# Twelve products of zeros around the turning of the second batch's tokens, in a mixture-of-experts and attention kernel

## The diff under test

`keep_warm` is called twice more, for six products each: ahead of the turning of the second batch's tokens and behind it. The products go to bank 1, which holds nothing at that time. Their operands are zeros set at the start, so they wait for nothing of their own, and nothing reads their result.

```diff
     WARM = 9
+    WARM_TOKENS, WARM_KEYS = 6, 6
...
             keys(0, bank[0])
             values_made(0, bank[2])
+            keep_warm(WARM_TOKENS, bank[1])
             tokensT(1, bank[3])
+            keep_warm(WARM_KEYS, bank[1])
 
             def scores(p, b, i):
```

## The computation

```python
x = x + moe(x, cond)                       # 8 experts, top 2, one shared expert
xn = layernorm(x, g_in)
q = (xn @ Wq).reshape(b, n, 16, 64) * 64 ** -0.5
k, v = split(xn @ Wkv)                     # one head for all 16 query heads
sim = where(masked, -max, einsum('bhid,bjd->bhij', q, with_null(k)) + bias)
out = einsum('bhij,bjd->bhid', softmax(sim), with_null(v)) @ Wo
x = x + layernorm(out, g_out)
```

## Baseline

| | |
|---|---|
| time, median of 3 | 218.51 us (216.71 to 219.71) |
| profiled execution: its own time, span | 218.94 us, 217.2 us |
| mean granted TensorE clock over the span | 0.95 |
| TensorE busy | 202.7 us (93%), 1254 products |
| VectorE busy | 172.8 us (80%) |
| ScalarE busy | 132.4 us (61%) |
| GpSimd busy | 60.0 us (28%) |
| chain that ended last, by engine | PE 75%, DVE 10%, DMA 4%, issue 4%, ACT 2% |

### Profiler output for the unedited kernel

One profiled execution on the slowest core, in us unless ns is written; L12 is line 12 of the kernel. 1 busy time (PEld: TensorE's weight loads), 2 busy tenths in 40 slices (PEclk: granted clock), 3 DMA queues, 4 the chain that ended last, 5 costly groups with the idle time before them and its releaser, 6 DMA issues.

```text
span 217.2 us, 4139 instructions
## 1 busy us (share of the span) xinstructions
PE 202.7 (93%) x1254; PEld 150.6 (69%) x1254; DVE 172.8 (80%) x501; ACT 132.4 (61%) x372; POOL 60.0 (28%) x153
## 2 busy tenths in 40 slices
PE   7997999859999999999999999999999999999950
PEld 3675799749865877768587776858677685867630
DVE  5898669876698879688887969888796988878585
ACT  2633410516695868777786877778587777857400
POOL 6480002710133313230531323053132205200111
PEclk9969999965599999999999999999999999999995
DMA  5759400000001045018105501810451171010003
GB/s 142 213 117 368 154 5 0 3 0 2 0 0 56 4 125 191 28 57 236 53 6 129 190 25 50 245 54 5 119 177 51 56 237 54 5 48 25 29 9 88
DMA packets 20536, 18.22 MB, mean 84 GB/s; under 512 B 6042, under 2 KB 16419, under 8 KB 20515
## 3 DMA queue, kind: packets, MB, share of 16 engines
q1 hardware_dynamic: 19986, 17.70, 27.4%
q10 hardware_dynamic: 528, 0.26, 0.4%
HBM read 17.19 MB, written 0.77 MB: 83 GB/s over the span
## 4 chain that ended last, share of the span: by engine, by line
PE 75%; DVE 10%; DMA 4%; issue 4%; ACT 2%; SPq 1%; POOL 1%; POOLq 0%; DVEq 0%; ACTq 0%
PE bank L875 59%; PE bank L1058 15%; DMA gate_sb<-L_cond_w_gate_dram 2%; DMA inv_wide<-inv_dram 1%; DVE hidden L624 1%; DMA inv_dram<-inv_rows 1%; POOL rstd L389 1%; ACT hidden L558 1%; DVE score L648 1%; DVE headsT L808 1%; DVE q_both L719 1%; POOLq L60 0%; DVE stats L691 0%; DVE x_sb L831 0%; PE bank L1000 0%
## 5 line engine op out<-in xcount | busy, mean ns | idle before, releaser
L558 ACT ACTIVATE hidden<-neg_s,neg_max 128x512 f32<-128x512 f32 (+3 forms) x128 | 70.7, 554 | 27.5 <-DVE neg_max L785 27.2
L785 DVE CUSTOM_DVE_ANT_0 neg_s<-bank,bias_sb,neg_null_now 128x512 f32<-128x512 f32 (+3 forms) x128 | 66.4, 548 | 22.4 <-PE bank L875 21.7
L1058 PE MATMUL bank<-ident,hidden 128*128 128x128 f32 x320 | 49.1, 277 | 0.2 <-ACT hidden L558 0.2
L875 PE MATMUL bank<-k_hi,q_both 128*128 128x512 f32 (+3 forms) x128 | 47.4, 375 | 1.3 <-DVE k_lo L731 1.3
L875 PE MATMUL bank<-probsT,v_sb 128*64 128x512 f32 (+3 forms) x256 | 44.6, 451 | 0.0
L875 PEld LDWEIGHTS bank<-k_hi,q_both 128*128 128x128 f32 x128 | 25.2, 197 | 22.5 <-issue 13.0
L875 PE MATMUL bank<-k_lo,q_one 65*128 65x512 f32 (+3 forms) x128 | 39.1, 335 | 0.0
L1058 PEld LDWEIGHTS bank<-ident,hidden 128*128 128x128 f32 x320 | 36.7, 142 | 3.2 <-ACT hidden L558 0.5
L263 ACT ACTIVATE probsT<-bank 128x512 f32<-128x512 f32 x40 | 23.7, 594 | 11.8 <-PE bank L1058 11.4
L265 DVE COPY probsT<-bank 128x512 f32<-128x512 f32 x40 | 27.4, 685 | 1.4 <-PE bank L1058 1.4
L875 PEld LDWEIGHTS bank<-k_lo,q_one 65*128 65x128 f32 x128 | 25.5, 199 | 1.0 <-issue 0.2
(11 more groups left out here) (153 smaller groups left out, 257.1 us busy)
## 6 DMA issues: line engine op xcount, KB each, us to landing
bias_sb<-fside_16xSxS_dram SPq DMA_DIRECT2D x8, 512.0 KB, 5.3
inv_wide<-inv_dram SPq DMA_DIRECT2D x30, 128.0 KB, 2.9
bias_sb<-fside_16xSxS_dram SPq DMA_DIRECT2D x8, 384.0 KB, 4.5
bias_sb<-fside_16xSxS_dram SPq DMA_DIRECT2D x8, 256.0 KB, 3.9
bias_sb<-fside_16xSxS_dram SPq DMA_DIRECT2D x8, 128.0 KB, 3.0
wq_sb<-L_cond_Wq_dram SPq DMA_DIRECT2D x1, 512.0 KB, 3.5
wo_sb<-L_cond_Wo_dram SPq DMA_DIRECT2D x1, 512.0 KB, 9.1
out_dram<-x_sb SPq DMA_DIRECT2D x4, 128.0 KB, 1.8
```

Of the source, the lines that this page charges most:

```text
L558: nc.scalar.activation(probs[:, b, h, at_t[t]:at_t[t] + w], neg_s[:, (b + i) % 2, off:off + w], ACT.Exp, bias=neg_max[:, b, h * QT + t:h * ...
L785: nc.vector.tensor_tensor_reduce(out=neg_s[:, (b + i) % 2, off:off + w], in0=S_BANK[(b + i) % 2][:, off:off + w], in1=bias_sb[:, par, h, a ...
L875: return nc.tensor.matmul(o, a, b, start=start, stop=stop, skip_group_check=loose)
L1058: last = nc.tensor.transpose(T_BANK[(b + i) % 2][:, cols(c)], probs[:, b, h, at:at + P], ident[:])
```

## Expected

Half-clock TensorE, busy for all of 47 to 58 us, was taken to bound the kernel there; 5.0 us gained, less about 1 for handovers and 0.2 for overrun, stated as 3.9 net: 218.5 - 3.9 = 214.6 us, range 212.6 to 217.4.

## On the chip

Faster: a run takes 1.6% less time than it did.

| | before | after |
|---|---|---|
| median | 218.71 us (216.71 to 219.71) | 215.39 us (214.95 to 215.79) |
| ratio | | 0.9842, 95% interval 0.9806 to 0.9877 |
| profiled execution: own time, span | 218.94, 217.2 us | 215.30, 213.6 us |
| mean granted clock | 0.95 | 0.985 |
| TensorE busy | 202.7 us | 200.9 us |

In a second measurement the same two kernels took 219.27 and 215.21 us, ratio 0.9808 (0.9789 to 0.9827). Medians here are over all executions and ratios over the undisturbed ones, so the two can differ slightly (one of thirteen executions of the kernel before, at 320.92 us, is out of that second ratio). TensorE executes twelve products more and is busy 1.8 us less.

A forecast was written before the change was run, and what follows sets the result against it.

The forecast's parts named there:

- the fast clock saves 5.0 us of busy time: From 47 to 58 us: TensorE's 11.0 busy us at half clock shrink to about 6.0, a gain of 5.0.
- about 1 us comes back in handovers to VectorE and ScalarE: Behind the sped-up stretch: two further handovers to ScalarE and VectorE, with the second batch's low-half tokens, give back about 1 us.
- The low half of the second batch's tokens: VectorE began it at 48.67 us and could begin at about 48.0; the second batch's keys still need it.
- The net gain: Whole kernel: net gain 3.9 us, from 218.5 to 214.6 us.
- the second block may overrun its wait by 0.2 us: Wait for the keys' low half, 1.28 us: six products take about 1.4 us, overrunning by at most 0.2.
- zero products might cost 0.39 us each, as the nine at the start: Both waits: each six would take 2.35 us, overrun by 0.8 and 1.1, leaving a gain near 2 and 216.5 us.
- the clock falls later, with half of the gain lost: Between 47 and 55 us: TensorE, now fast, waits so much that the clock falls later, giving back about half.
- the clock falls near 45 us all the same and the kernel ends at 219.8 us: Strongest way to end slower: second six run at half clock, 2.6 us against a 1.28 wait; about 219.8 us.

The follow-up runs named there:

- the second block alone: Changed kernel with only the six products behind the turning kept: 216.06 us against 219.16 before, ratio 0.9839; measured again 216.76 against 219.27, ratio 0.9869.
- the first alone: Changed kernel with only the six products ahead of the turning kept: median 218.52 us against 219.16 before, ratio 0.9887 (0.9822 to 0.9952).

## Afterwards

### Why the prediction was right

**The main cause.** The change makes the kernel 1.6 to 1.9% faster (218.71 to 215.39 us in one measurement, 219.27 to 215.21 in another) because it keeps TensorE at 2.4 GHz through a stage that it crossed at 1.2 GHz before. From 46.7 to 58.8 us the kernel before was at a granted clock of 0.50 and TensorE was its limit, busy for all 12.02 us; after the change the clock there is 1.00 and the stage takes 8.26 us. With twelve zero products of 8 columns in each place, instead of six of 512, the order of the work is the same but the clock fell to 0.50 all the same, and nothing was gained: 219.89 us against 219.16. So it is the clock that pays. It stayed up with the wide products and fell with the narrow ones, twelve or thirty-six of them.

**That the fast clock saves 5.0 us of busy time: right in size, in part by luck.** The prediction shrank 11.0 us to 6.0, by the factor 0.55. The stage that gained was 12.02 us long and shrank to 7.07, by the factor 0.59. The saving, 4.95 us, fits because a base that was too short met a factor that was too low.

**That about 1 us comes back in handovers to VectorE and ScalarE: right.** The new waits sum to 1.19 us, chiefly 0.45 for VectorE behind the first scores and 0.73 for ScalarE ahead of the second batch's scores. The low half of the second batch's tokens, forecast to start at about 48.0 us, started at 48.02. TensorE is still busy for 7.07 of the stage's 8.26 us; the rest is now these two waits.

**The net gain.** The prediction's own terms, 5.0 less 1 less 0.2, give 3.8 and not the 3.9 that it states, a slip of no weight. The stage gained 3.76 us. The medians gained 3.3 and 4.1, so the forecast of 3.9 lies between them.

**That the second block may overrun its wait by 0.2 us: it did not.** The second six took 1.46 us, and the first scores started 0.06 us behind the low half of the keys, before and after. The forecast set the products against the wait of 1.28 us as it stood; but the turning ahead of that wait had become shorter at full clock (0.65 us against 0.76), and from its start to the first scores it is 2.05 us in both kernels.

**That zero products might cost 0.39 us each, as the nine at the start: refuted.** They cost 0.24. The nine at the start took 3.53 us in the kernel before and up to 4.02 in the other traces, and with the second block alone, where the granted clock was 0.50, the zeros ran 0.43 us apart. The clock column reads 1.00 over the first microseconds of every trace here. It can't be right there: the eight products that turn the input `x` at about 5 us, the same in every kernel, take from 1.04 to 1.91 us from trace to trace. So the nine most likely ran for the most part at half clock, and a row from the start of a trace is a poor price for full clock.

**That the clock falls later, with half of the gain lost: it did not happen with both blocks, but it did with the first alone.** In the trace of that kernel the clock was at full speed at 45 us, fell at about 49.6 and was half until past 56; the four executions took 215.7 to 219.5 us, median 218.52 against 219.16.

**That the clock falls near 45 us all the same and the kernel ends at 219.8 us: its first half happened with the second block alone, and cost less.** The clock fell at 44.6 and 45.2 us in two traces, the six zeros ran at half clock (2.73 us in one, 2.6 forecast) and the first scores came 1.3 and 0.6 us late. Yet this kernel took 216.06 and 216.76 us against 219.16 and 219.27, because the clock was back at 48.0 and 48.6 us instead of 58.8, which that rival had left out. So the second block alone gives most of the gain. The first block, by preventing the fall at all, adds 1.0 to 1.2 us between the start of the turning and the second batch's scores, and 0.85 to 1.55 by the medians. With 36 narrow products in each wait the clock fell too and the kernel took 221.17 us against 219.27; but there the products did not delay the scores, which still found 0.50 us of the second wait bare, so those 1.9 us are not that rival's mechanism.

The Trainium skill ("TensorE: Matmul & The Clock Gate", section "What's actually happening") says that full speed is not the default: "the default state is throttled, and activity releases the throttle." The traces agree in so far as the clock fell to 0.50 only behind stretches of waits or of narrow products. The same page of the Trainium skill ("HAM oscillation — how this bites in real kernels") has the clock fall across long waits of an idle engine. Here it fell at about 45.1 us in the kernel before, behind a single wait of 1.53 us and during the turning; it fell at about 45.9 us with 36 narrow products in each wait, after 1.42 busy microseconds of 1.5; and it did not fall across a wait of 1.15 us between wide products. So the wait alone, and busy time alone, would both have misled.

**What stays open.** From the second batch's scores to the end the kernel took 158.44 us before and 158.89 after. It need not be the change's doing: the second trace of the changed kernel has 158.59 us, and the two traces with narrow products, which gained nothing, have 158.8 and 159.0. Why the first block alone gave 215.7 us in one execution and 219.5 in another is known only in part: the mean granted clock was 0.984 in the fast one and 0.958 to 0.970 in the other three, so there the clock fell for a shorter time or not at all, but what decides that was not traced. The same page of the Trainium skill (section "What you observe") gives the point at which the clock rises in a row of products as variable from run to run; here the fall moved too, from 44.6 to 45.2 us between two traces of the kernel with the second block alone. Whether narrow products that leave no wait bare would hold the clock was not tried, and why 36 of them made the kernel slower than it was before is open.

### What to carry to other kernels

Look for a stretch in which TensorE is busy all the time at a granted clock of 0.50 while no other engine is: there the clock is the bound, and what it is worth is a good two fifths of the busy time (here 4.95 of 12.02 us) less the waits that a faster engine will meet at the next handovers (here 1.19). Then look at the thin stretch just ahead of the fall, and fill each of its waits with wide products that depend on nothing and are no longer than the wait at full clock; the narrow ones tried here did not help. Filling only the first of two waits moved the fall to a later place; filling only the second let the clock fall but brought it back some ten microseconds sooner, and gave most of the gain. A half-clock stretch in which another engine sets the pace can be worth next to nothing, as the next section shows.

### What the runs showed of the hardware that I had not expected

**The clock can fall while TensorE has no idle time.** The dip that the change leaves alone begins at 11 us, in a kernel whose TensorE had no idle time from 8 to 11 us. TensorE's timeline of the kernel before shows what it did there:

```profile
8.52 1.06 PE L875 MATMUL bank<-wtT,xT 128*128 128x8 f32 x8
9.51 0.41 PE L875 MATMUL bank<-wgT,condT 64*128 64x32 f32 x2
9.85 1.06 PE L875 MATMUL bank<-wtT,xT 128*128 128x8 f32 x8
10.76 1.02 PE L875 MATMUL bank<-q_hi,q_both 128*128 128x512 f32 x2
```

Its stages:

```profile
8.00:11.00 3.00, 3.00 (x22) 2.71 (x22) 2.77 (x5) 1.82 (x4) 2.67 (x5) 1.00 0.53 176
11.00:14.40 3.40, 3.40 (x9) 2.62 (x9) 2.94 (x9) 0.85 (x2) 2.96 (x4) 0.50 0.50 95
```

Products of 8 and 32 columns fill the time, and at 11 us the clock is at one half. It looks like the same thing as with the 36 narrow zeros, in the kernel's own work. But the clock column is doubtful so early, and the fall doesn't come every time: six of the eight traces have it, between 11.0 and 12.5 us, and two don't, behind the same products. That full speed was there before it is sure in the traced changed kernel, where wide products run 0.23 us apart from 11.8 us until the clock falls at about 12.5. That the narrow products are its cause is a reading and not shown.

**And that dip cost nearly nothing.** In the second trace of the changed kernel it is absent:

```profile
11.00:16.00 5.00, 5.00 (x25) 4.17 (x25) 4.00 (x10) 1.95 (x4) 4.58 (x7) 1.00 0.56 123
```

That execution took 215.09 us, and the one whose trace has the dip (0.66 over the same 5 us) 215.30. Such a difference of 0.21 us is within the scatter of the four executions (215.03 to 215.72). Without the dip TensorE is merely further ahead and waits longer, to about 20 us, for VectorE: from 18.5 to 20.5 us it is busy for 0.86 us instead of 1.60.
